# Eight stages merged into two programs, with the Hadamard fold inside the first attention

## What was changed

The stages become lists of steps with a name and a number, and a program is one list in which the steps of several stages are sorted into each other. There are two programs: (a0, fold, f0, a1, f1) and (a2, f2, a3, f3). Between the stages of one program there is no barrier; each PSUM bank is handed from a stage to the next by a semaphore (leaves, handed_over).

- The steps of the fold stand among the second sequence's heads of a0. The fold has two PSUM banks in place of six, goes through the matrices in the order down, act, mul, and its pairings of act and mul, which VectorE did, are done by GpSimd.
- The first steps of a stage for sequence 0 (turn x, split it, first hidden chunks or first projections) stand among the last steps of the stage before for sequence 1. The attentions a1 and a3 project sequence 0 before x of sequence 1 is turned.
- The shares of the table look-up are 0.35, 0.5, 0.85, 1.0 behind a0, f0, a1, f1. The FFN keeps three hidden chunks in place of all.
- At the start, the identity and x of sequence 0 are loaded first, then the first weights, then the table, x of sequence 1 and the masks.
- xT, the norm's tiles and PSUM are placed once; other tiles at fixed offsets.

```diff
+def bring(order, stage, steps, behind):
+    taken = [(stage, step, k) for step, k in steps]
+    for step in taken:
+        order.remove(step)
+    at = order.index(behind) + 1
+    order[at:at] = taken
+
+def perform(nc, stages, order):
+    def play(steps):
+        for stage, step, k in order:
+            if step in steps[stage]:
+                steps[stage][step](k)
+    with nc.Block() as block:
...
+        @block.tensor
+        def _(pe):
+            play({stage: stage.tensor(pe) for stage in stages})
...
-def hadamard_fold(nc, name, sources, w, beside=Beside()):
-    BANKS = 6
...
+def fold_stage(nc, m_, sources, w, ring, ring_free):
+    for n in ("down", "act", "mul"):
...
+            if s < RING:
+                pe.wait_ge(*ring_free)
+            else:
+                pe.wait_ge(folded_lo, s + 1 - RING)
...
+            elif n == "act":
+                sources.wait(pool, "act")
+                pool.wait_ge(paired, 6)
+                cross(pool, one, sources.raw["act"], "act", 1)
...
-    schedule = [("turn_x", s) for s in range(SEQS)]
-    schedule += [("sides", 0), ("sides", 1), ("v", 0), ("sides", 2), ("split", 0), ("split", 1), ("sides", 3), ("v", 1)]
+    schedule = [("set_pads", 0), ("turn_x", 0), ("x_split", 0), ("sides", 0), ("sides", 1), ("v", 0), ("split", 0), ("split", 1), ("turn_x", 1), ("x_split", 1)]
+    schedule += [("sides", 2), ("sides", 3), ("v", 1)]
...
-LUT_DONE = {"s0": 0.62, "fold": 0.62, "s1": 0.78, "s2": 0.86, "s3": 1.0, "s5": 1.0, "s6": 1.0}
+def into_heads(order, ffn, count, heads):
+    bring(order, heads, [("set_pads", 0), ("turn_x", 0)], (ffn, "down", count - 4))
+    bring(order, heads, [("x_split", 0)], (ffn, "down", count - 3))
+    bring(order, heads, [("sides", 0)], (ffn, "down", count - 2))
+    bring(order, heads, [("sides", 1), ("v", 0)], (ffn, "measure", 1))
+
+def from_heads(order, heads, ffn, turning, splitting, opening):
+    bring(order, ffn, [("turn_x", 0)], (heads, *turning))
+    bring(order, ffn, [("x_split", 0)], (ffn, "turn_x", 0) if turning == splitting else (heads, *splitting))
+    bring(order, ffn, [("hidden", 0), ("beside", 0)], (heads, *opening))
+    bring(order, ffn, [("hidden", 1), ("halves", 0), ("beside", 1)], (heads, "turn_out", 1))
+    bring(order, ffn, [("hidden", 2), ("halves", 1), ("down", 0), ("beside", 2)], (heads, "out", 1))
+
+LUT_DONE = {"a0": 0.35, "f0": 0.5, "a1": 0.85, "f1": 1.0}
...
+            order = in_order(start, a0, fold, f0, a1, f1)
+            for what, behind in (("down1", 1), ("down2", 3), ("down4", 5), ("act", 7)):
+                bring(order, fold, [("cross", what)], (a0, "values", (1, behind)))
+            bring(order, fold, [("scale", "factors"), ("scale", "down")], (a0, "values", (1, 0)))
+            for n in range(8):
+                bring(order, fold, [("fold", 2 * n)], (a0, "scoresT", (1, 8 + n)))
+                bring(order, fold, [("fold", 2 * n + 1)], (a0, "values", (1, 7 + n)))
+            bring(order, fold, [("cross", "mul")], (fold, "fold", 7))
+            bring(order, start, [("cast", 0)], (a0, "q", (0, 3)))
+            bring(order, f0, [("turn_x", 0)], (a0, "values", (1, 15)))
+            bring(order, f0, [("x_split", 0)], (a0, "out", (1, 13)))
+            bring(order, f0, [("hidden", 0), ("beside", 0)], (a0, "turn_out", (1, 15)))
+            bring(order, f0, [("hidden", 1), ("halves", 0), ("beside", 1)], (a0, "out", (1, 15)))
+            into_heads(order, f0, 16, a1)
+            from_heads(order, a1, f1, ("values", 7), ("values", 7), ("divide", 3))
+            perform(nc, (start, a0, fold, f0, a1, f1), order)
...
+            order = in_order(a2, f2, a3, f3)
+            bring(order, f2, [("turn_x", 0), ("x_split", 0), ("hidden", 0), ("beside", 0)], (a2, "values", 3))
+            bring(order, f2, [("hidden", 1), ("halves", 0), ("beside", 1)], (a2, "out", 1))
+            bring(order, f2, [("hidden", 2), ("halves", 1), ("down", 0), ("beside", 2)], (a2, "measure", 1))
+            into_heads(order, f2, 12, a3)
+            from_heads(order, a3, f3, ("values", 15), ("values", 15), ("divide", 6))
+            perform(nc, (a2, f2, a3, f3), order)
```

More of the change, by code:

```diff
@@ L15 @@
 from contextlib import ExitStack
+from dataclasses import dataclass, field
+from typing import Callable
 import numpy as np
@@ L78, in clear_semaphores, with __init__, take @@
         self.nc.all_engine_barrier()
+class Region:
+    def __init__(self, ap):
+        self.ap, self.taken = ap, 0
+    def take(self, *shape, dt=F32):
+        size = int(np.prod(shape))
+        view = self.ap[:, self.taken:self.taken + size]
+        self.taken += size
+        assert self.taken <= self.ap.shape[1], (self.taken, self.ap.shape)
+        if dt is not F32:
+            view = view.bitcast(dt)
+        if len(shape) == 1:
+            return view
+        axes = "abcde"[:len(shape)]
+        return view.rearrange(f"p ({' '.join(axes)}) -> p {' '.join(axes)}", **dict(zip(axes, shape)))
@@ new lines, with __init__, take @@
+class Room:
+    def __init__(self, nc, base, name, first, size):
+        self.nc, self.base, self.name, self.at, self.end = nc, base, name, first, first + size
+    def take(self, *shape, dt=F32, name=""):
+        tensor = self.nc.alloc_sbuf_tensor_at(f"{self.name}{name}_{self.at}", [P, *shape], dt, offset=self.base + 4 * self.at)
+        self.at += -(-int(np.prod(shape)) // 8) * 8
+        assert self.at <= self.end, (self.name, name, self.at, self.end)
+        return tensor[:]
+@dataclass(eq=False)
@@ new lines, with nothing, in_order @@
+class Stage:
+    schedule: list
+    sync: Callable
+    tensor: Callable
+    scalar: Callable
+    vector: Callable
+    gpsimd: Callable
+    leaves: dict = field(default_factory=dict)
+def nothing(eng):
+    return {}
+def in_order(*stages):
+    return [(stage, step, k) for stage in stages for step, k in stage.schedule]
+def bring(order, stage, steps, behind):
[4 more added lines that the diff above has]
+    order[at:at] = taken
@@ new lines, in perform, with _ @@
+def perform(nc, stages, order):
[4 more added lines that the diff above has]
+    with nc.Block() as block:
+        @block.sync
+        def _(sp):
+            play({stage: stage.sync(sp) for stage in stages})
+        @block.tensor
+        def _(pe):
+            play({stage: stage.tensor(pe) for stage in stages})
+        @block.scalar
+        def _(act):
+            play({stage: stage.scalar(act) for stage in stages})
+        @block.vector
+        def _(dve):
+            play({stage: stage.vector(dve) for stage in stages})
+        @block.gpsimd
+        def _(pool):
+            play({stage: stage.gpsimd(pool) for stage in stages})
@@ L155, in round_hi @@
     def round_hi(self, act, i):
+        if i == 0 and self.after is not None:
+            self.after(act)
         act.wait_ge(self.loaded[i % self.RING], 16 * (i // self.RING + 1))
@@ L284, in sync @@
     def sync(self, sp, slot, slots):
-        if slot == 0 and self.after is not None:
+        if slot == 0:
             self.after(sp)
@@ new lines, in ffn_stage @@
+    schedule = [("turn_x", 0), ("x_split", 0)]
+    for n in range(SLOTS):
+        b, m = divmod(n, M)
+        schedule.append(("hidden", n))
+        if n >= 1:
+            schedule.append(("halves", n - 1))
+        if n >= 2:
+            schedule.append(("down", n - 2))
+        schedule.append(("beside", n))
+        if m == 2 and b > 0:
+            schedule.append(("measure", b - 1))
+        if m == 3 and b < SEQS - 1:
+            schedule.append(("turn_x", b + 1))
+        if m == 4 and b > 0:
+            schedule.append(("normalise", b - 1))
+        if m == 4 and b < SEQS - 1:
+            schedule.append(("x_split", b + 1))
@@ new lines, in gpsimd, with measure, besides @@
+    def gpsimd(pool):
+        def measure(b):
+            norm.invert_root(pool, first + b)
+        def besides(n):
+            beside.gpsimd(pool, n, SLOTS)
+        return {"measure": measure, "beside": besides}
+    leaves = {n: (h32_ready, SLOTS) for n in range(BANKS)}
+    for b in range(SEQS):
+        leaves[X_BANKS[b]] = (turned.lo, first - SEQS + b + 1)
+        leaves[D_BANKS[b]] = (norm.z_ready, first + b + 1)
+    return Stage(schedule, sync, tensor, scalar, vector, gpsimd, leaves)
@@ new lines, in heads_stage, with oT @@
+    stackedO = rooms["stackedO"].take(2, 2, TOK)
+    inv_sum = rooms["inv_sum"].take(2, 4, 4)
+    o = rooms["o"].take(SEQS, TILES, DIM)
+    def oT(part, s):
+        return xT[:, s, part]
+    pS = [bank(2 * j, 2) for j in range(2)]
+    pST = bank(4, 2)
+    pV, pT = bank(6), bank(7)
+    X_BANKS = (pT, pS[0][:, 0])
+    TURN_OUT, OUT = (pS[0][:, 0], pV), (pS[0][:, 1], pT)
+    set_up = m_.sem("set_up")
+    sides_ready, v_ready, v_copied = m_.sem("sides_ready"), m_.sem("v_ready"), m_.sem("v_copied")
@@ new lines, in heads_stage @@
+    o_turned, oT_hi, oT_lo, out_ready = m_.sem("o_turned"), m_.sem("oT_hi"), m_.sem("oT_lo"), m_.sem("out_ready")
```

(174 more changed lines are left out.)

2387 lines of the change are left out of this document (1110 added, 1277 removed).

## The computation

```python
x = L0_attn_x
x = _layernorm(x + _L0_attn_ref(x, ...))   # 16 query heads of 128, one key/value head
x = _layernorm(x + _L0_ffn_ref(x, ...))    # Hadamard transforms before both matmuls, hidden 1024
x = _layernorm(x + _L1_attn_ref(x, ...))   # 16 heads of 16, rotary, causal
x = _layernorm(x + _L1_ffn_ref(x, ...))    # ternary weights, hidden 1024
x = _layernorm(x + _L2_attn_ref(x, ...))   # latent attention, 16 heads of 16 + 8
x = _layernorm(x + _L2_ffn_ref(x, ...))    # ternary weights, hidden 704
x = _layernorm(x + _L3_attn_ref(x, ...))   # 32 query heads of 8 on 8 key/value heads, rotary
x = _layernorm(x + _L3_ffn_ref(x, ...))    # weights looked up in a table of 16, hidden 688
return x
```

## Baseline

| | |
|---|---|
| Time, median of 3 | 697.5 us (697.13 to 710.58) |
| Profiled execution | 696.81 us |
| Its span on the slowest core | 695.0 us (cores: 685.4 to 695.0) |
| TensorE busy (matmul) | 534.9 us, 77% |
| VectorE busy | 424.3 us, 61% |
| ScalarE busy | 298.2 us, 43% |
| GpSimd busy | 153.7 us, 22% |
| Mean granted TensorE clock, slowest core | 0.805 |

### Its profile

The page is one execution under the profiler, slowest core; times in us unless marked ns, Lnnn a source line. Parts: engine busy times, 40 slices in busy tenths (PEclk is TensorE's granted clock), DMA queues, the critical chain, the costliest instruction groups (busy, mean ns, idle before and its releaser), DMA issues. The chain is left out here.

```text
span 695.0 us, 9778 instructions; the slowest of 8 cores (685.4 to 695.0 us)
## 1 busy us (share of the span) xinstructions
PE 534.9 (77%) x3578; PEld 440.2 (63%) x3578; DVE 424.3 (61%) x777; ACT 298.2 (43%) x533; POOL 153.7 (22%) x159
## 2 busy tenths in 40 slices
PE   3598898888449868798938779795586789988584
PEld 2598898887238757455528658684576455544584
DVE  2666798894754765634636849999365735452334
ACT  2447777663136734543627511000241545454231
POOL 0023453431332343101010039080003000000001
PEclk9689999999788988555968958998697656558798
DMA  7790122120002101111012010100001000000100
GB/s 170 208 267 14 54 96 83 67 69 1 0 0 71 39 28 45 44 45 46 12 21 74 12 46 8 51 12 22 21 19 46 1 22 24 1 1 1 46 1 32
DMA packets 13919, 31.59 MB, mean 45 GB/s; under 512 B 2736, under 2 KB 5936, under 8 KB 13488
## 3 DMA queue, kind: packets, MB, share of 16 engines
q1 hardware_dynamic: 12336, 26.25, 12.7%
q0 software_dynamic: 1536, 4.72, 2.1%
HBM read 28.08 MB, written 2.88 MB: 45 GB/s over the span
## 5 line engine op out<-in xcount | busy, mean ns | idle before, releaser
L440 POOL TENSOR_SCALAR all_lut_bit<-all_lut_buffers 128x384 uint8<-128x384 bf16 (+1 forms) x36 | 42.9, 1191 | 153.7 <-DVE all_lut_buffers L419 103.2
L397 ACT ACTIVATE all_lut_buffers<-all_lut_low_bit,all_lut,all_lut_steps 128x384 f32<-128x384 bf16 x96 | 66.5, 703 | 13.5 <-DVE all_lut_buffers L419 13.5
L639 PE MATMUL s_pH<-s_xT,all_of_ffn 128*128 128x256 f32 x368 | 57.4, 311 | 8.6 <-DVE s_xT L725 8.6
L558 POOL TENSOR_TENSOR s_rstd<-s_mean_var,all_eps 128x2 f32<-128x2 f32 x16 | 3.1, 194 | 275.1 <-DVE s_mean_var L549 275.1
L639 PEld LDWEIGHTS s_pH<-s_xT,all_of_ffn 128*128 128x128 f32 x368 | 53.1, 217 | 10.6 <-DVE s_xT L725 10.4
L1279 ACT ACTIVATE s_probs<-s_pST 128x1024 f32<-128x1024 f32 (+1 forms) x48 | 45.8, 954 | 31.0 <-PE s_pST L1175 15.7
L1356 DVE TENSOR_REDUCE s_q_pad<-s_pS 128x4 f32<-128x1024 f32 x32 | 38.7, 1224 | 32.5 <-PE s_pS L1156 32.4
L419 DVE COPY_PREDICATED all_lut_buffers<-all_lut_bit,all_lut_buffers 128x384 f32<-128x384 uint8 x84 | 52.7, 628 | 1.2
L2057 PE MATMUL s_pQ<-s_xT,a_q 128*128 128x256 f32 x192 | 33.6, 318 | 6.4 <-DVE s_qT L2249 6.1
L1196 PE MATMUL s_pV<-s_probs,s_v 128*32 128x256 f32 (+1 forms) x384 | 37.4, 530 | 1.4 <-ACT s_probs L1279 1.4
L1132 PE MATMUL s_pT<-all_ident,s_q_pad 128*128 128x128 f32 x116 | 29.1, 399 | 9.6 <-ACT s_kT L1271 7.5
(11 more groups left out here) (235 smaller groups left out, 1266.3 us busy)
## 6 DMA issues: line engine op xcount, KB each, us to landing
a_split_raw<-in_a_q SPq DMA_DIRECT2D x4, 512.0 KB, 5.9
a_split_raw<-in_a_out SPq DMA_DIRECT2D x4, 512.0 KB, 4.9
all_shared<-in_f_act SPq DMA_DIRECT2D x1, 1024.0 KB, 8.3
all_shared<-in_f_mul SPq DMA_DIRECT2D x1, 1024.0 KB, 11.6
all_shared<-in_f_down SPq DMA_DIRECT2D x1, 1024.0 KB, 14.3
a_split_raw<-in_f_act SPq DMA_DIRECT2D x2, 512.0 KB, 8.6
a_split_raw<-in_f_mul SPq DMA_DIRECT2D x2, 512.0 KB, 7.3
a_split_raw<-in_f_down SPq DMA_DIRECT2D x2, 512.0 KB, 3.8
```

The costliest lines, as they stand in the source:

```text
L397: self.nc.scalar.activation(self.leaf(c, v), self.low_bit[:, c % 2], ACT.Identity, scale=self.steps[:, v:v + 1], bias=self.lut[:, 2 * v:2 ...
L440: pool.tensor_scalar(to, of, self.THRESHOLDS[k], None, ALU.is_ge).then_inc(self.compared, 1)
L639: last = pe.matmul(bank[:, side], weights[:, wp, c, m * P:(m + 1) * P], xT[:, par, xp, c], start=side == 0 and c == 0 and (wp, xp) == prod ...
```

## A guess before measuring

TensorE's waiting at stage borders, not its work, was taken as the bound. Fold about 20 us, five borders about 33 and start some 4 sum to 57 us: 697.5 goes to 640 us, range 612 to 672.

## On the chip

The kernel now needs 4.8% less time.

The changed kernel takes 664.6 us (median of 4; lowest 661.9), beside 704.0 us of the kernel before in the same comparison. The ratio is 0.952, with a 95% interval of 0.946 to 0.958; it leaves out the executions that ran slower throughout at a lower clock, so it is not the quotient of the two medians. The forecast was 640 us: the direction was right, the gain about half of the 57 us.

What follows compares the result with a forecast made beforehand.

Steps and rivals of the forecast that it cites:

- the 57 us: Whole kernel: the summed gain forecast from the fold, five merged borders and the start, 697.5 to 640 us.
- The end is set by waiting at the borders: Stage borders: TensorE's waiting, not its work, sets the end; 32.5 us of restart waits at seven borders.
- The restart behind a barrier: Seven stage borders: TensorE waits for the restart after each barrier, 4.6 us each, 32.5 us in all.
- Five borders at 6.5 us each, 33 us: Five more merged borders: each gives back 4.6 us of restart and 2 us of thin steps and slow clock.
- The fold at 20 us: Fold moved under a0's second sequence: some 10 us of work stay, 15 us standing and a restart go.
- VectorE can take the fold's share because the table look-up leaves it: First attention, a0: VectorE has room because the look-up's share done there falls from 0.62 to 0.35.
- 4 us at the start: Kernel start: loading x before the masks and dropping the first barrier gives some 4 us, without a row.
- The way to a slower kernel: Unready early steps block attention, fold stretches a0's VectorE by 35 us, borders only move waits: 715 us; slower 0.06.

## Looking back

### Why the prediction was right in its direction and too large in its size

The forecast was 640 us from 697.5; measured was 664.6 us, 0.952 of the kernel before, 33 us by the profiled spans. (The attentions are a0 to a3, the FFNs f0 to f3, in their order; stage times below are medians of the eight cores of a profile, where nothing else is said.) The main cause of this gain is the sorting of the next stage's first steps, and of the fold, among the last steps of the other sequence. With the first steps of all later stages put back behind the stage before, but with the fold inside a0 and still without barriers, the kernel takes 695.6 us instead of 664.6. With the fold and f0's first steps alone put back, it takes 689.2 us. The two gains overlap at f0's border and aren't to be added.

- **"The end is set by waiting at the borders": right.** Before, TensorE waited 32.5 us at seven restarts. With its waits for x to be turned and split these were 45.0 us; afterwards 24.5 us are left, one restart of 8.6 us and 15.9 us of waits for x at the merged borders.
- **"The restart behind a barrier" as the name of that wait: wrong, though it didn't change the forecast.** With the barriers gone and, but for the fold, nothing sorted, TensorE waited 33.5 us for x to be split at the same places, and 42.1 us with the restart that is left, against 45.0. The wait is the chain of norm, transpose and split on engines that work in program order; what shortens it is other work put into it, not a missing barrier.
- **Five borders at 6.5 us each, 33 us: right for the FFNs and too high for the attentions.** f1, f2 and f3 became shorter by 11.4, 6.3 and 15.4 us, and the granted clock in f1 and f3 was 1.00, where it had been 0.85 and 0.87 on the slowest core. The two merged attentions gained little: a1, with the look-up's shares of before, 2.1 us (96.2 against 98.3); a3 became 1.7 us longer, with f3's first steps inside it. a2 became 7.9 us longer: 3.6 us of it are the one restart left (8.6 against 5.0 us), which the forecast took as unchanged, and f2's first steps lie in it too. With the look-up at its old shares all that stands behind f0 is 24.4 us shorter (412.1 against 436.5).
- **The fold at 20 us: the step that failed.** The forecast moved some 10 us of TensorE's work into a0 and took 15 us of standing and a restart of 4.6 us out. With the look-up's shares of before, which cost the same in all (665.1 us), f0 ends at 244.2 instead of 254.3 us, some 10 us sooner; 4.3 of these come from the start, so the fold with f0's border gains about 6 us and not 20. Three things in it were wrong. First, "VectorE can take the fold's share because the table look-up leaves it": the look-up left a0 for a1, and was on the path there too; with its shares of before a1 took 96.2 us instead of 115.7, and a0 ended 17.8 us later. Second, what GpSimd's pairings do to VectorE was put at nothing: while GpSimd runs a pairing, VectorE's predicated copies for the look-up wait, 65.5 us in sum instead of 50.8, and the attention's maxima wait behind them. With the pairings cut to a few columns a0 was 10.1 us shorter and the kernel took 655.7 us instead of 664.6. Third, and smaller, TensorE's work and the restart were read wrongly from the rows, as the lines below the list show.
- **4 us at the start: right in size, by an estimate that no row supported, but not on the core that set the profiled time.** The first scores of a0 come at 24.5 instead of 29.7 us, and in the four other kernels with this start at 25.4 to 27.4 us, so 2.3 to 5.2 us sooner. On the slowest core of the changed kernel they come at 29.9 us, since TensorE waits 4.1 us there for q's split weights (at most 2.7 us on the other cores) and then 7.2 us for q.
- **The way to a slower kernel** (early steps hold up the attention behind them, and the full VectorE stretches a0) named the right mechanism. From its first scores to its end a0 took 161.9 us instead of 147.6, a stretch of 14.3 us, and 178.8 us with the look-up's shares of before, a stretch of some 31 us, where that case had 35. (Its 715 us is not worked out: 697.5 + 35, less the 20 us of the fold, is 712.5 us.) The kernel is faster even so, because the borders did more than move their waits (45.0 to 24.5 us) and the 32.8 us between a0 and f0 went.

The fold in the kernel before, on TensorE:

```profile
184.28 5.76 PE L861 MATMUL f_fold_bank<-f_fold_act_crossed,all_f_H 128*128 128x512 f32 x8 [8.44 <-DVE f_fold_act_crossed L845]
189.87 3.60 PE L861 MATMUL f_fold_bank<-f_fold_mul_crossed,all_f_H 128*128 128x512 f32 x8
200.32 6.29 PE L861 MATMUL f_fold_bank<-f_fold_down_crossed,all_f_H 128*128 128x256 f32 x16 [6.86 <-DVE f_fold_down_crossed L845]
```

The forecast read a slice that ended at 200 us, ahead of the last line. TensorE's work was 15.5 us and not some 10 (14.4 us in the changed kernel), its standing 15.3 us, and the restart behind it 2.0 us and not the mean of 4.6, so that 17.3 us could be won and not 20. In the kernel with the pairings cut short a0 was still 12.7 us longer than with the fold and f0's first steps behind it (151.8 against 139.1 us, from its first scores to its end). That this lies near the 10 us of the forecast is luck, as the 10 were a part of 15.5.

In sum, at equal shares of the look-up: up to f0's end some 10 us where 24 were forecast (fold and start), behind it 24.4 where 33 were. That is 34 of 57 us.

Two Trainium skill rules bear on this. The Trainium skill, "SBUF — State Buffer", section "Who interferes with whom", says that a VectorE instruction with two SBUF inputs contends with a GpSimd instruction that reads SBUF, and that the one that comes first holds the other up. The trace agrees, in that predicated copies (mask and data in SBUF) of 0.6 us took up to 5.08 us beside a pairing, and steps of VectorE with one of their inputs in PSUM didn't change (0.47 us for the two splits of q that ran beside a pairing, 0.47 to 0.49 for the others). It goes further in one point: the copy that began at 129.02 us waited for the pairing that began at 131.28 us too, so one that came later went ahead of it. The Trainium skill, "GPSIMD Engine Reference", section "Key points", has VectorE at about twice GpSimd's speed for elementwise work: the trace agrees, as a pairing took 1.22 us on VectorE before and 2.40 us on GpSimd after.

Left open: why the restart between the two programs takes 3.6 us longer was seen and not tried; how much of the FFNs' gain, and of a1's loss, goes through the clock is not separated; and whether the pairings on VectorE, as before, would be cheaper than their meeting with the look-up was not tried either.

### What to carry to other kernels

A barrier between stages need not be what a border costs: here it was the chain of norm, transpose and split (42.1 us of waits without barriers, 45.0 with them), and it shrank when work of another sequence stood inside it on every engine's list (24.5 us). Work done "beside" a stage is free only where the engine that does it isn't ahead of something the slowest engine waits for, so moving it from a full stage to another is to be priced in both: here 19.7 us in a0 and f0 against 19.5 us in a1. Before work goes to an idle GpSimd, look at what VectorE runs at that time: an engine with time to spare can still hold another up.

### What the runs showed of the hardware that was not expected

A VectorE predicated copy of 128 x 384 with its mask and its data in SBUF takes 0.59 us (median of 84 in each kernel), and up to 5.08 us while two GpSimd tensor operations of 2.4 us each follow one another: it waited through both. In the two runs where no whole pairing stood beside a copy, the longest of the 84 was 0.89 us. Other GpSimd steps do it on a smaller scale: in the kernel before, where no pairing met a copy, the two longest took 1.48 and 1.67 us, each beside two GpSimd additions of 0.73 to 0.76 us. One case shows it the other way round: in the kernel before, a GpSimd pairing that began at 186.41 us, while VectorE ran two of its own (1.22 us each from 186.25 us on), took 4.41 us, the three after it 2.34 to 2.36.
